# Two bias rows fetched once and copied to all partitions by GpSimd, and VectorE summing the context that it rounds

## The edit

The two biases are no longer fetched 128 times each. Each is fetched as one row of 4 KB, and GpSimd's `partition_broadcast` copies the row to all partitions. The first row is fetched by ScalarE's queue at the start and lies where `bb1` comes later, so the fetch of `bb1` waits for the copy; the second lies where `a0` was. In `round_part` VectorE uses an instruction that also accumulates the sum, so ScalarE's `sum_part` passes are gone.

```diff
@@ block.sync
-            sp.dma_start(bias[:, :], b0.partition_broadcast(P)).then_inc(b0_in, 16)
...
+            sp.wait_ge(b0_spread, 1)
             sp.dma_start(bb1[:, :], bb1_t).then_inc(bb1_in, 16)
-            sp.wait_ge(x1_biased, 1)
-            sp.dma_start(bias[:, :], b1.partition_broadcast(P)).then_inc(b1_in, 16)
+
+            sp.wait_ge(low_done, 1)
+            sp.dma_start(b1_row[0:1, :], b1).then_inc(b1_in, 16)
@@ block.gpsimd
+            def spread_first_bias():
+                pool.wait_ge(b0_in, 16)
+                nc.gpsimd.partition_broadcast(bias[:, :], b0_row[0:1, :]).then_inc(b0_spread, 1)
+
+            def spread_last_bias():
+                pool.wait_ge(b1_in, 16)
+                pool.wait_ge(x1_biased, 1)
+                nc.gpsimd.partition_broadcast(bias[:, :], b1_row[0:1, :]).then_inc(b1_spread, 1)
...
                 pool.wait_ge(y8_act, len(ROUND_ACT))
-                if LATE_SUMS:
-                    pool.wait_ge(late_sums, len(LATE_SUMS))
+                pool.wait_ge(y8_dve, len(ROUND_DVE))
...
             cast(6)
+            spread_first_bias()
             small_term_of_x1()
             inverse_deviation(1).then_inc(rstd_ready, 1)
             context_means()
             inverse_deviation(2).then_inc(rstd_ready, 1)
+            spread_last_bias()
             inverse_deviation(3).then_inc(rstd_ready, 1)
@@ block.vector
-                nc.vector.tensor_scalar(y8[:, t, c], ctx_raw[:, t, c], inv_s2, z2_mid, ALU.mult, ALU.add).then_inc(y8_dve, 1)
+                nc.vector.scalar_tensor_tensor(out=y8[:, t, c], in0=ctx_raw[:, t, c], scalar=inv_s2,
+                                               in1=z2_mid.to_broadcast([P, c.stop - c.start]), op0=ALU.mult, op1=ALU.add,
+                                               accum_out=y2_sum[:, n:n + 1]).then_inc(y8_dve, 1)
...
             def add_first_bias():
-                dve.wait_ge(b0_in, 16)
+                dve.wait_ge(b0_spread, 1)
@@ block.scalar
             def shift_last_bias():
-                act.wait_ge(b1_in, 16)
+                act.wait_ge(b1_spread, 1)
...
             act.dma_start(scalars[0:1, :], q_scalars).then_inc(scalars_in, 16)
+            act.dma_start(b0_row[0:1, :], b0).then_inc(b0_in, 16)
...
             turned_high(0, 0)
-            sum_part(3)
             turned_high(2, 1)
             round_part(4)
             turned_high(1, 0)
-            sum_part(5)
             round_part(6)
...
             w0_high(1, 1)
-            sum_part(8)
             second_expert()
```

More of the change, by code:

```diff
@@ L41, in two_layer_kernel @@
     ROUND_DVE = [3, 5, 8]
-    LATE_SUMS = [3, 5, 8]
     CAST_POOL = [1, 2, 3, 4, 5, 6]
@@ L112, in two_layer_kernel @@
         split_rows = {"x1": (t_hi0, t_lo0), "e": (t_hi0, t_lo0), "x2": (t_hi1, t_lo1), "x3": (t_hi1, t_lo1)}
-        a0, _ = place("a0", [P, KT, LOW], F32)
+        a0, a0_at = place("a0", [P, KT, LOW], F32)
+        b1_row, _ = place("b1_row", [P, D], F32, over=a0_at)
         a1, _ = place("a1", [P, KT, ER], F32)
         bb0, _ = place("bb0", [P, D], F32)
-        bb1, _ = place("bb1", [P, D], F32)
+        bb1, bb1_at = place("bb1", [P, D], F32)
+        b0_row, _ = place("b0_row", [P, D], F32, over=bb1_at)
         ident, _ = place("ident", [P, P], F32)
@@ L124, in two_layer_kernel @@
         mean_cols, _ = place("mean_cols", [P, P], F32R)
-        mean_rows, mean_rows_at = place("mean_rows", [P, D], F32R)
-        unread, _ = place("unread", [P, 4, D], I8, over=mean_rows_at)
+        mean_rows, _ = place("mean_rows", [P, D], F32R)
         sum_cols, _ = place("sum_cols", [P, P], F32R)
@@ L181, in two_layer_kernel @@
         consts_ready, more_consts, pool_step = sem("consts_ready"), sem("more_consts"), sem("pool_step")
+        b0_spread, b1_spread = sem("b0_spread"), sem("b1_spread")
         y1_ready, q2_pool, rstd0_ready, rstd_ready, ctx_mean_ready = (
@@ L200, in two_layer_kernel @@
             sem(n) for n in ("factors_ready", "coef_ready", "pv_mean_done", "mean3_ready", "x3_biased", "out_ready"))
-        wide_ready, y8_act, late_sums, turned_hi, hi_done, raw_done = (
-            sem(n) for n in ("wide_ready", "y8_act", "late_sums", "turned_hi", "hi_done", "raw_done"))
+        wide_ready, y8_act, turned_hi, hi_done, raw_done = (
+            sem(n) for n in ("wide_ready", "y8_act", "turned_hi", "hi_done", "raw_done"))
         w0_hi_done, ctxt_hi_done, ctx_hi_done, w1_hi_done = (
@@ L752, in round_part @@
                                      accum_out=y2_sum[:, n:n + 1]).then_inc(y8_act, 1)
[L754 to L759, removed]
             def terms_of_x1(h):
```

## The program it belongs to

```python
x = x + fake_quant(ln(x)) @ fake_quant(ctx)          # layer 0: both rounded to 8 bits
h = ln(x)
x = x + h @ base_w.T + base_b + 2 * lora_of_top_2_of_8_experts(h)
q = ln(x)                                            # layer 1
x = x + softmax(q @ ctx.T) @ ctx
h = ln(x)
x = x + h @ W.T + bias + sum_n(2 * lora_weights[n] * lora_n(h))
```

## Baseline

| | before |
|---|---|
| median of three runs | 94.05 us (93.87 to 95.19) |
| profiled execution: its own time | 93.95 us |
| span, slowest core (core 1) | 92.0 us |
| spans of the other seven cores | 88.1 to 89.2 us |
| TensorE matmul busy on core 1 | 77.0 us (84%) |
| VectorE / ScalarE / GpSimd busy on core 1 | 71.1 / 61.9 / 19.3 us |
| data moved by core 1 | 18.98 MB, of it 2 x 512 KB for the biases |
| ScalarE's waits for transposed context, core 1 | 3.3 us in all |
| the same, core 6 (span 88.1 us) | none |

### One profiled run, no edit

The page is one execution under the profiler, slowest core; times in us unless marked ns, Lnnn a source line. Parts: engine busy times, 40 slices in busy tenths (PEclk is TensorE's granted clock), DMA queues, the critical chain, the costliest instruction groups (busy, mean ns, idle before and its releaser), DMA issues.

```text
span 92.0 us, 1304 instructions; the slowest of 8 cores (88.1 to 92.0 us)
## 1 busy us (share of the span) xinstructions
PE 77.0 (84%) x384; PEld 56.8 (62%) x384; DVE 71.1 (77%) x124; ACT 61.9 (67%) x93; POOL 19.3 (21%) x44
## 2 busy tenths in 40 slices
PE   0499977979299997699989289999999999999950
PEld 0244635634167984573758077888888799989730
DVE  0396877879999984998996089948998999997060
ACT  4308799999999895989870799599998274000100
POOL 6415445772000054000079000000000006000000
PEclk9999999999999999999999985999999999999999
DMA  2999999999999999989999999999410000000015
GB/s 34 347 201 287 321 298 351 322 218 346 329 321 290 344 296 265 153 153 258 319 225 230 267 301 333 335 364 292 171 46 0 0 7 0 0 0 0 0 42 186
DMA packets 5767, 18.98 MB, mean 206 GB/s; under 512 B 770, under 2 KB 1026, under 8 KB 5762
## 3 DMA queue, kind: packets, MB, share of 16 engines
q1 hardware_dynamic: 5760, 18.91, 70.2%
q10 hardware_dynamic: 2, 0.00, 0.0%
HBM read 18.38 MB, written 0.52 MB: 206 GB/s over the span
## 4 chain that ended last, share of the span: by engine, by line
PE 41%; DMA 26%; SPq 23%; issue 4%; DVE 2%; ACT 1%; DVEq 0%
DMA ctxt<-ctx_t 26%; PE acc_a L1015 19%; PE acc_b L1015 9%; SPq L250 8%; PE aux L1015 6%; SPq L247 6%; SPq L269 4%; SPq L264 3%; SPq L267 2%; PE aux L1127 2%; PE tp L941 2%; DVE x_sb L614 2%; ACT ctxt_hi L736 1%; PE acc_a L1083 1%; PE acc_a L1134 1%
## 5 line engine op out<-in xcount | busy, mean ns | idle before, releaser
L301 POOL TENSOR_SCALAR small<-small 128x1 f32<-128x1 f32 x3 | 4.5, 1501 | 47.6 <-ACT rows L788 25.5
L391 DVE TENSOR_TENSOR w_lo<-w,w_hi 128x1024 fp32r<-128x1024 f32 x8 | 9.5, 1219 | 0.3 <-ACT w_hi L732 0.2
L401 DVE TENSOR_TENSOR ctx_lo<-ctx_raw,ctx_hi 128x1024 fp32r<-128x1024 f32 x8 | 9.7, 1218 | 0.1
L406 DVE TENSOR_TENSOR w_lo<-w,w_hi 128x1024 fp32r<-128x1024 f32 x8 | 9.4, 1217 | 0.0
L751 ACT ACTIVATE y<-ctx_raw,small 128x1024 int8<-128x1024 f32 (+1 forms) x6 | 7.0, 1166 | 3.6 <-DMA ctx_raw<-ctx 3.5
L746 ACT ACTIVATE w_hi<-w 128x1024 fp32r<-128x1024 f32 x8 | 8.0, 1050 | 0.9 <-DMA w<-w_t 0.9
L732 ACT ACTIVATE w_hi<-w 128x1024 fp32r<-128x1024 f32 x8 | 8.3, 1054 | 0.4 <-DMA w<-w_t 0.4
L741 ACT ACTIVATE ctx_hi<-ctx_raw 128x1024 fp32r<-128x1024 f32 x8 | 7.9, 1044 | 0.0
L1015 PE MATMUL acc_b<-w_hi,t_hi 128*128 128x512 f32 (+1 forms) x24 | 6.6, 368 | 1.4 <-ACT w_hi L732 1.4
L336 POOL CAST q<-y 128x1024 bf16<-128x1024 int8 x6 | 6.5, 1084 | 4.9 <-ACT y L751 3.6
L396 DVE TENSOR_TENSOR ctxt_lo<-ctxt,ctxt_hi 128x1024 fp32r<-128x1024 f32 x4 | 4.8, 1218 | 3.3 <-ACT ctxt_hi L736 3.3
(11 more groups left out here) (186 smaller groups left out, 189.2 us busy)
## 6 DMA issues: line engine op xcount, KB each, us to landing
w<-w_t SPq DMA_DIRECT2D x16, 512.0 KB, 21.5
ctx_raw<-ctx SPq DMA_DIRECT2D x7, 512.0 KB, 10.0
ctxt<-ctx_t SPq DMA_DIRECT2D x4, 512.0 KB, 23.2
bb<-bb_t SPq DMA_DIRECT2D x2, 512.0 KB, 21.2
bias<-b SPq DMA_DIRECT2D x2, 512.0 KB, 20.8
a<-a_t SPq DMA_DIRECT2D x1, 544.0 KB, 17.1
x_sb<-x SPq DMA_DIRECT2D x1, 512.0 KB, 3.9
ctx_raw<-ctx SPq DMA_DIRECT2D x2, 256.0 KB, 12.9
```

The source lines that it names most:

```text
L391: nc.vector.tensor_tensor(out=w0_lo[:, h, pk(i), :], in0=w0[:, h, pk(i), :], in1=w0_hi[:, h, pk(i), :].bitcast(F32), op=ALU.subtract).then ...
L401: nc.vector.tensor_tensor(out=ctx_lo[:, k, :], in0=ctx_raw[:, k, :], in1=ctx_hi[:, k, :].bitcast(F32), op=ALU.subtract).then_inc(ctx_lo_do ...
L406: nc.vector.tensor_tensor(out=w1_lo[:, h, pk(i), :], in0=w1[:, h, pk(i), :], in1=w1_hi[:, h, pk(i), :].bitcast(F32), op=ALU.subtract).then ...
```

## Timing with the edit

New time over old: 1.126, so slower.

The changed kernel takes 108.02 us (median of four runs, 106.75 to 109.4) against 94.27 us for the kernel before on the same chip: a ratio of 1.126, with a 95% interval of 1.110 to 1.143. (In some executions, of the kernel before too, the cores of one die took longer at a lower granted clock, once 94.0 to 95.0 us at 0.86 to 0.88 beside 86.8 to 88.7 us at 0.98 to 1.00; all ratios in this document are formed from the other executions alone, here 106.75 us and a further one of 105.87, and so are not the quotients of the medians, here 1.146.) It is slower by an eighth. All eight cores are slower: their spans are 99.9 to 105.0 us, where they were 88.1 to 92.0.

A forecast was written before the change was run, and what follows sets the result against it. Late transposed-context transfers were taken to hold the slowest core, with TensorE nearly always busy from 57 us. Gains of 1.7 (queue), 0.4 (clock) and 0.3 (ScalarE), less 0.3 unforeseen, gave 2.1 us: 92.0 us, range 90.1 to 93.9.

The forecast's parts named there:

- theory A: Formed after the traces: GpSimd exchanges loaded code ahead of each copy and the next ordinary operation, 6 to 15 us each.
- a copy of a few us is hidden: GpSimd's two bias copies fall into its idle stretches of 11.13 and 25.49 us, so they cost no time.
- The rival: GpSimd's copy takes over 11 us or slows VectorE, delaying the inverse deviation of x1: 96 us; slower, chance 0.08.
- The gain of 1.7 us from the shorter queue: 512 KB less directly ahead of the transposed-context transfers, at 315 GB/s, takes 1.7 us off TensorE's wait of 2.12.
- The fused sums: Three passes taken from ScalarE, mostly before 20 us, gain 0.3 us; VectorE's fused rounding costs what it cost.

## Review

### Why the prediction was wrong

I had predicted 92.0 us, faster by 2.1; it became 108.02, slower by 13.8 in the medians (ratio 1.126).

**The main cause.** With `partition_broadcast` in its program GpSimd stood still ahead of the first copy and again ahead of the next ordinary operation. No row of the profile says what it did there; each stretch shows as a gap ahead of the next operation. On the slowest core the two took 10.0 and 14.9 us around a copy of 1.89 us. The inverse deviation of x1 stands behind them in GpSimd's program; it began 15.7 us late (48.19 us against 32.47), ScalarE waited 16.1 us for it with two pieces of weight behind that wait, and TensorE stood 15.0 us. With GpSimd filling the bias tile with zeros in place of both copies the loss shrank to 0.7% (1.007, 1.003 to 1.011); with copies of 8 columns in place of 1,024 it stayed (109.46 us against 97.79). With both copies kept whole, a code library loaded explicitly ahead of the first, the small operations behind them rewritten as `tensor_tensor`, and the standard library loaded again after GpSimd's last operation, one such stretch was left on the way to the inverse deviation, and the loss was 1.2% (1.012, 1.001 to 1.023). Without the load at the end there was a stretch of 12.6 to 13.8 us at the start, and the kernel took 107.92 us against 97.42. So the stretches came and went as theory A expects of an exchange of GpSimd's code; that they are one is my reading, which no row shows.

**The step that failed: "a copy of a few us is hidden".** The prediction said that the two copies fall into stretches in which GpSimd is idle for 11.13 and 25.49 us. The copies are short indeed (1.3 to 2.2 us), and the second idle stretch did hold its copy with the gap ahead of it: with only the last bias copied, the kernel took 97.41 us against 97.79. The first stretch had 11.13 us, and the first copy with the gaps ahead of and behind it took 19.5 to 26.8 us on the eight cores. I had sized the operation and not what stands around it. The first gap and the copy would nearly have fitted: they ended at 31.7 to 33.6 us on the eight cores, and the idle stretch had ended at 32.47 on the slowest core of the kernel before. It is the gap behind the copy, 8.9 to 14.9 us, that holds the chain. The gaps were 5.7 to 6.0 us long where DMA is quiet (ahead of the second copy; on core 0 0.01 of the DMA engines' time from 66 to 71 us), and 8.3 to 14.9 us where the transfers fill the DMA engines (0.98 from 20 to 31 us and 0.94 from 32 to 47); that the transfers are the reason no run isolates.

**The rival had the right chain, the wrong cause and too small a size.** The prediction named a GpSimd copy of over 11 us, or a slowed VectorE, as the way to a slower kernel, and put it at 96 us with a chance of 0.08. The chain was as it said: inverse deviation, then all behind it. But the copy was short (1.89 us), and what delayed the chain were the gaps ahead of and behind it, 24.9 us together on the slowest core. VectorE was slowed beside the copy, by 1 us.

**The gain of 1.7 us from the shorter queue did not show.** I had taken the 2.12 us wait of TensorE for transposed context on one core for a property of the kernel. In that execution ScalarE waited 3.3 us for it on core 1, 1.3 on core 2, and on six cores not at all. With fills in place of the copies no core waited for it, but none did either in the run that fetched both biases to all partitions as before and changed only the sums. These two ran at a mean granted clock of 0.86 to 0.88, the kernel before at 0.98 to 1.00, so they are no like comparison; in the run with one gap left, at 0.98 to 1.00, no core waited for it either, but the kernel before has no profile from that chip. So the wait belonged to two cores of one execution, and what the shorter queue is worth against it cannot be said from these runs.

**The fused sums.** The prediction gave them 0.3 us; alone they measured 0.998 (0.994 to 1.003). That VectorE's rounding would cost the same was wrong: with the sum a part of 128x1024 took 1.27 us at its fastest and 0.08 for reading the sum, in place of 0.80, and half a part 0.75 and 0.08 in place of 0.55. It cost no time that can be measured.

### What to carry to other kernels

Before GpSimd is given an operation of another kind than those around it, look in a trace at the idle time ahead of it and ahead of the next operation, which may be an old one: here the price came with the operation and not with its bytes (10.13 and 11.85 us around a copy of 8 columns, 10.01 and 14.88 around one of 1,024), and it showed only as unexplained gaps. Put such operations where nothing that others wait for stands behind them in GpSimd's program for some 27 us (the copy and its two gaps took 19.5 to 26.8 here), or try what took the gap behind the first copy away here: the library loaded explicitly ahead of it, and the small operations all written as `tensor_tensor` (the two were changed together; the next operation followed at 41.59 us on 39.96 + 1.76). If the kernel loads a library by itself, look at its own start as well: 12.6 to 13.8 us there, and 0.49 with the standard library loaded at the end. And a wait seen on one of eight cores in one execution is not yet a wait to be counted in full.

### What the runs showed that I had not expected

- The gap beside a copy was not of one length. It was 5.7 to 6.0 us where next to no data moved (ahead of the second copy of the changed kernel), 7.2 to 9.7 us ahead of the second copy when only that one was left and the DMA engines were 0.5 to 0.75 busy (mean from 52 to 62 us), and 8.3 to 14.9 us under full DMA traffic. Within one execution the eight cores differed by up to 6 us (8.9 to 14.9 behind the first copy).
- A load at the end of the kernel changed its start. The kernel that loaded a library ahead of its first copy, and no other afterwards, stood 12.6 to 13.8 us ahead of its first `affine_select`; one more load at its end took this away (0.49 us). I read it as code that outlives the execution; the runs show the two starts, not what was loaded.
- VectorE lost time beside the copy. On every core of the changed kernel the four subtractions (low part of the first weight) during which the copy ran took 5.59 to 5.60 us, and with fills in its place 4.62; on core 0 one of them took 2.14 us, the others 1.22. So 0.97 us were lost; by what, the runs do not show. In the run that changed only the sums, VectorE's rounding of half a part and a GpSimd `cast` that overlapped it were slowed likewise: the rounding took 1.50 to 1.61 us in place of 0.75, or the cast 1.50 to 1.58 in place of 1.04.
- After the 15 us without a matmul the granted clock was low (0.53 in the mean from 40 to 50 us, 0.62 from 50 to 56), and the next eight matmuls of 128x512 took 3.4 us (from 51.67 to 55.08), where eight of the same kind had taken 2.0 us (from 28.29 us on). The clock was back at 0.92 in the mean from 56 to 70 us.
